# Two graph layers: biases and a diagonal added by accumulating DMAs, nearer epilogue places, four more unsplit blocks

## The diff under test

1. Layer 0's bias, layer 1's bias and layer 1's beta on the diagonal of `adj` are no longer added by VectorE. GpSimd issues DMAs that add a prepared 256 KB array from HBM to the tile in SBUF: 8 for the first bias, 8 for the second, 8 for the diagonals. ScalarE no longer builds the scaled diagonals; a new input holds them. The two constant bias tiles and their loads go.
2. Most epilogue places move nearer to the block that completes a group.
3. Four of layer 0's blocks in column J = 7 (I = 4, 2, 1, 0) are multiplied unsplit, from a new tile `last_scaled`.

```diff
-DIAGONAL_AHEAD, BETA_AHEAD = 3, 7
-COPY_OUT = 5
-RESIDUAL, STATS, MOMENTS, SHIFT = 8, 8, 9, 11
-NORMALISE, SPLIT_X1 = 12, 14
-STATS1, MOMENTS1, SHIFT1, NORMALISE1, STORE1, BIAS1 = 12, 15, 18, 20, 22, 15
+DIAGONAL_AHEAD, BETA_AHEAD, DEVIATION, BIAS_BEHIND = 2, 7, 6, 2
+COPY_OUT = 2
+RESIDUAL, STATS, MOMENTS, SHIFT = 4, 5, 6, 8
+NORMALISE, SPLIT_X1 = 10, 12
+STATS1, MOMENTS1, SHIFT1, NORMALISE1, STORE1 = 8, 10, 12, 13, 15
...
+LATE_WHOLE = {(LAST, I) for I in (4, 2, 1, 0)}
...
-        self.whole = layer == 0 and J < WHOLE
+        self.whole = layer == 0 and (J < WHOLE or (J, I) in LATE_WHOLE)
...
-        b0_sb, b1_sb = sb("b0_sb", [P, T * F]), sb("b1_sb", [P, T * F])
...
-        beta_diagonal = fold_f
...
+                pool.wait_ge(scaled_ready, t + 1)
+                pool.dma_start(feat[:, t, :], b0, accum_op=ALU.add).then_inc(biased0[t], 16)
+
+            def deviation(e):
                 pool.wait_ge(var_ready, e + 1)
                 nc.gpsimd.tensor_tensor(vareps[:, :], meanvar[:, :, 1], eps[:, :], ALU.add).then_inc(pool_step, 1)
                 if e >= 1:
...
                 pool.wait_ge(pool_step, NP + e + 1)
                 nc.gpsimd.tensor_tensor(rstd[:, :], vareps[:, :], neg_half[:, :], ALU.pow).then_inc(rstd_ready, 1)
 
+            def add_bias(e):
+                pool.wait_ge(x1_ready, e + 1)
+                pool.dma_start(feat[:, ORDER[e], :], b1, accum_op=ALU.add).then_inc(biased1[ORDER[e]], 16)
+
+            def add_beta(u):
+                pool.wait_ge(block_in[u.load.slot], u.load.arrived)
+                pool.dma_start(diagonal(u.load.slot), beta_diagonal[u.I, :, :].rearrange("p (k c) -> p k c", k=T),
+                               accum_op=ALU.add).then_inc(beta_added[u.I], 16)
+
+            for e in range(NP):
+                deviation(e)
+                if e >= BIAS_BEHIND:
+                    add_bias(e - BIAS_BEHIND)
+            betas = [u for u in flow if u.layer == 1 and u.J == u.I]
+            add_beta(betas.pop(0))
+            for e in range(NP - BIAS_BEHIND, NP):
+                add_bias(e)
+            for e in range(NP, 2 * NP):
+                while betas and betas[0].position - BETA_AHEAD <= flow[done_at[e]].position + DEVIATION:
+                    add_beta(betas.pop(0))
+                deviation(e)
...
-                    if u.J == u.I:
-                        act.wait_ge(diagonal_ready, diagonals_before(u))
+                    if u.J == u.I and u.layer == 0:
+                        act.wait_ge(diagonal_ready, u.I + 1)
+                    if u.J == u.I and u.layer == 1:
+                        act.wait_ge(beta_added[u.I], 16)
...
-                act.wait_ge(half_used, 2 * u.index + 2)
+                act.wait_ge(*(whole_used, u.index + 1) if u.whole else (half_used, 2 * u.index + 2))
...
-            def scale_diagonal(s):
-
-                if s >= 1:
-                    act.wait_ge(diagonal_ready, NP + s)
-                else:
-                    act.wait_ge(y_ready, NP - WHOLE)
-                    act.wait_ge(consts_in, 80)
-                    act.wait_ge(ident_done, 1)
-                for k in range(T):
-                    last = nc.scalar.activation(beta_diagonal[:, k * P:(k + 1) * P], ident[:, :], ACT.Copy,
-                                                scale=beta_sb[:, s * T + k:s * T + k + 1])
-                last.then_inc(beta_ready, 1)
...
-                y = scaled[:, t, :] if t < WHOLE else fold_f[:, :]
+                y = scaled[:, t, :] if t < WHOLE else fold_f[:, :] if t < LAST else last_scaled[:, :]
...
-                if t == 0:
-                    vec.wait_ge(consts_in, 80)
-                link(nc.vector.tensor_tensor(feat[:, t, :], feat[:, t, :], b0_sb[:, :], ALU.add))
+                if t >= WHOLE:
+                    vec.wait_ge(y_ready, t - WHOLE + 1)
...
+                    vec.wait_ge((biased0 if e < NP else biased1)[u.I], 16)
                     if e >= NP:
-                        vec.wait_ge(biased_ready, e - NP + 1)
...
-            def add_bias(s):
-
-                vec.wait_ge(x1_ready, NP)
-                nc.vector.tensor_tensor(feat[:, s, :], feat[:, s, :], b1_sb[:, :], ALU.add).then_inc(biased_ready, 1)
 
             def late_diagonal(u):
 
                 own = diagonal(u.load.slot)
                 vec.wait_ge(block_in[u.load.slot], u.load.arrived)
-                if u.layer == 0:
-                    added = ident_wide
-                else:
-                    vec.wait_ge(beta_ready, u.I + 1)
-                    added = beta_diagonal[:, :].rearrange("p (k c) -> p k c", k=T)
-                nc.vector.tensor_tensor(own, own, added, ALU.add).then_inc(diagonal_ready, 1)
+                nc.vector.tensor_tensor(own, own, ident_wide, ALU.add).then_inc(diagonal_ready, 1)
...
-                        if o in (STATS1, STATS1 + 2):
-                            row_stats(e, range(o - STATS1, o - STATS1 + 2))
+                        if STATS1 <= o < STATS1 + 2:
+                            row_stats(e, range(2 * (o - STATS1), 2 * (o - STATS1) + 2))
                         if o == MOMENTS1:
                             moments(e)
                         if o == SHIFT1:
                             shift_of(e)
-                    if e >= LAST and o == BIAS1:
-                        add_bias(e - LAST)
...
+                y = scaled[:, u.J, :] if u.J < WHOLE else last_scaled[:, :]
                 for k in range(T):
-                    last = nc.tensor.matmul(bank[u.I][:, :], scaled[:, u.J, k * F:(k + 1) * F],
-                                            slot_of(u.load.slot)[:, k * B:(k + 1) * B], start=opens(u.I), stop=False)
+                    last = nc.tensor.matmul(bank[u.I][:, :], y[:, k * F:(k + 1) * F],
+                                            slot_of(u.load.slot)[:, k * B:(k + 1) * B], start=opens(u.I),
+                                            stop=u.completes is not None and k == T - 1)
...
+    diagonals = np.zeros((NP, P, T, P), np.float32)
+    diagonals[:, range(P), :, range(P)] = np.asarray(L1_gnn_beta).reshape(NP, P, T).transpose(1, 0, 2)
+    arrays["beta_diagonal_in"] = diagonals.reshape(NP, P, T * P)
```

More of the change, by code:

```diff
@@ L196, in place_blocks, with two_gnn_layers @@
             last_reads(SLOTS + STAGING_SLOTS, LATE_Y_SLOTS, late_y_end))
-def two_gnn_layers(nc, x, adj, rows, w0t, b0, w1, b1, beta, out):
+def two_gnn_layers(nc, x, adj, rows, w0t, b0, w1, b1, beta, beta_diagonal, out):
     f32, f32r = mybir.dt.float32, mybir.dt.float32r
@@ L202, in two_gnn_layers @@
     program, stages, flow, load_stages, staging_waits, late_y_waits = place_blocks()
+    early_whole = 1 + max(u.index for u in [u for st in stages for u in st] + flow if u.whole and u.J < WHOLE)
     done_at = {u.completes: n for n, u in enumerate(flow) if u.completes is not None}
@@ L232, in two_gnn_layers @@
         agg = work[:, 2 * B:4 * B].rearrange("p (s c) -> p s c", s=2)
-        fold_f = sb("fold_f", [P, B])
+        fold_f, last_scaled = sb("fold_f", [P, B]), sb("last_scaled", [P, T * F])
         w0_sb, w1_sb = sb("w0_sb", [F, F]), sb("w1_sb", [F, F])
-        b0_sb, b1_sb = sb("b0_sb", [P, T * F]), sb("b1_sb", [P, T * F])
         ident = sb("ident", [P, P])
@@ L266, in two_gnn_layers @@
         normed, hi_x_ready, x1_ready = sem("normed"), sem("hi_x_ready"), sem("x1_ready")
-        beta_ready, biased_ready, scale_ready = sem("beta_ready"), sem("biased_ready"), sem("scale_ready")
+        beta_added, biased0, biased1 = ([sem(f"{n}{t}") for t in range(NP)] for n in ("beta_added", "biased0_", "biased1_"))
+        scale_ready = sem("scale_ready")
         stored = [sem(f"stored{i}") for i in range(STORES)]
@@ L303, in projected @@
             return bank[ORDER[2 + s % 2]]
-        def diagonals_before(u):
-            return u.I + 1 if u.layer == 0 and u.I < FROM_ROWS else 1 + [v for v in order_of_diagonals if v.J == v.I].index(u)
         whole_ident = ident[:, :]
         ident_wide = bass.AP(whole_ident.tensor, whole_ident.offset, [whole_ident.ap[0], [0, T], [1, P]])
-        order_of_diagonals = [u for st in stages for u in st if u.J == u.I] + [u for u in flow if u.J == u.I]
         block = ctx.enter_context(nc.Block())
@@ L343, in _ @@
                 if t == 0:
-                    sync.dma_start(b0_sb[:, :], b0).then_inc(consts_in, 16)
                     sync.dma_start(w0_sb[:, :], w0t).then_inc(consts_in, 16)
                     sync.dma_start(w1_sb[:, :], w1).then_inc(consts_in, 16)
-                    sync.dma_start(b1_sb[:, :], b1).then_inc(consts_in, 16)
                     sync.dma_start(beta_sb[:, :], beta).then_inc(consts_in, 16)
@@ L375, in _ @@
                 nc.gpsimd.tensor_tensor(dinv[:, columns(t)], power[:, :], positive[:, :], ALU.mult).then_inc(dinv_ready, 1)
-            for e in range(2 * NP):
+                pool.wait_ge(scaled_ready, t + 1)
+                pool.dma_start(feat[:, t, :], b0, accum_op=ALU.add).then_inc(biased0[t], 16)
+            def deviation(e):
```

(20 more changed lines are left out.)

## What the kernel has to compute

```python
def gnn0(X, A, W, b):
    A_hat = A + eye(4096)
    deg = sum(A_hat, axis=1)
    d = where(deg > 0, rsqrt(deg), 0)
    return ((d[:, None] * A_hat * d[None, :]) @ X) @ W.T + b

def gnn1(x, adj, kernel, bias, beta):
    scale = reciprocal(sum(adj, axis=1) + beta)
    agg = adj @ x + beta[:, None] * x
    return scale[:, None] * agg @ kernel + bias

x = layernorm(x + gnn0(x, adj, W, b))
x = layernorm(x + gnn1(x, adj, kernel, bias, beta))
```

## Where the time went without the edit

| | |
|---|---|
| median of 3 runs | 491.89 us (489.84 to 491.97) |
| profiled execution: own time, span | 491.76 us, 489.9 us |
| TensorE (PE) busy | 438.4 us, 89% of the span |
| VectorE (DVE) busy | 368.6 us, 75% |
| ScalarE (ACT) busy | 262.3 us, 54% |
| GpSimd (POOL) busy | 48.0 us, 10% |
| DMA | 161.43 MB, mean 330 GB/s |
| chain that ended last | PE 40%, DVE 25%, DMA 13%, ACT 10%, issue 6% |

### Its profile

The page is one execution under the profiler, slowest core; times in us unless marked ns, Lnnn a source line. Parts: engine busy times, 40 slices in busy tenths (PEclk is TensorE's granted clock), DMA queues, the critical chain, the costliest instruction groups (busy, mean ns, idle before and its releaser), DMA issues.

```text
span 489.9 us, 5078 instructions
## 1 busy us (share of the span) xinstructions
PE 438.4 (89%) x1784; PEld 291.4 (59%) x1784; DVE 368.6 (75%) x541; ACT 262.3 (54%) x333; POOL 48.0 (10%) x62
## 2 busy tenths in 40 slices
PE   4688979999978978998999897898999899999992
PEld 0022424444455556677767684686888787888881
DVE  0020709297899899689768897899899899989882
ACT  1000000003456077376456968987788878788852
POOL 0000000000100200001021133001010101011010
PEclk9759989999999998999999999999899999999998
DMA  8999999899995999999488687799799989996001
GB/s 339 413 423 417 423 417 421 309 423 391 418 348 203 423 415 395 425 422 415 144 285 320 253 285 258 261 360 381 270 384 355 387 323 395 356 397 260 23 1 43
DMA packets 24505, 161.43 MB, mean 330 GB/s; under 512 B 2848, under 2 KB 3104, under 8 KB 5408
## 3 DMA queue, kind: packets, MB, share of 16 engines
q1 hardware_dynamic: 23328, 159.02, 82.5%
q10 hardware_dynamic: 1152, 2.10, 1.1%
HBM read 159.01 MB, written 2.10 MB: 329 GB/s over the span
## 4 chain that ended last, share of the span: by engine, by line
PE 40%; DVE 25%; DMA 13%; ACT 10%; issue 6%; SPq 4%; POOL 1%; POOLq 0%; DVEq 0%; ACTq 0%
DVE low_blocks L545 11%; PE bank L761 9%; PE bank L776 9%; PE bank L778 9%; PE bank L777 9%; DVE work L538 6%; DMA blocks<-adj_in 5%; DMA staging_blocks<-adj_in 5%; ACT hi_a L400 5%; PE bank L830 3%; DMA blocks<-rows_in 2%; ACT work L428 2%; SPq L333 2%; PE bank L793 2%; DVE work L611 1%
## 5 line engine op out<-in xcount | busy, mean ns | idle before, releaser
L545 DVE TENSOR_TENSOR low_blocks<-blocks,hi_a 128x1024 fp32r<-128x1024 f32 x176 | 208.9, 1216 | 27.8 <-ACT hi_a L400 27.6
L400 ACT ACTIVATE hi_a<-blocks 128x1024 fp32r<-128x1024 f32 x176 | 181.7, 1055 | 54.5 <-PE bank L778 48.3
L776 PE MATMUL bank<-hi_a,hi_x 128*128 128x512 f32 x256 | 101.8, 398 | 5.9 <-DVE low_blocks L545 4.4
L778 PE MATMUL bank<-hi_a,lo_x 128*128 128x512 f32 x256 | 100.5, 392 | 0.0
L777 PE MATMUL bank<-low_blocks,hi_x 128*128 128x512 f32 x256 | 100.4, 392 | 0.0
L761 PE MATMUL bank<-blocks,scaled 128*128 128x512 f32 x208 | 91.9, 594 | 0.0
L761 PEld LDWEIGHTS bank<-blocks,scaled 128*128 128x128 f32 x208 | 39.1, 190 | 44.6 <-issue 43.3
L776 PE MATMUL bank<-hi_a,hi_y 128*128 128x512 f32 x128 | 53.1, 415 | 10.5 <-DVE low_blocks L545 6.2
L776 PEld LDWEIGHTS bank<-hi_a,hi_x 128*128 128x128 f32 x256 | 48.5, 189 | 18.6 <-DVE low_blocks L545 6.0
L778 PEld LDWEIGHTS bank<-hi_a,lo_x 128*128 128x128 f32 x256 | 48.5, 189 | 10.3
L777 PEld LDWEIGHTS bank<-low_blocks,hi_x 128*128 128x128 f32 x256 | 48.4, 189 | 9.6
(11 more groups left out here) (78 smaller groups left out, 361.7 us busy)
## 6 DMA issues: line engine op xcount, KB each, us to landing
blocks<-adj_in SPq DMA_DIRECT2D x120, 1024.0 KB, 6.9
early_blocks<-adj_in SPq DMA_DIRECT2D x12, 1024.0 KB, 14.2
staging_blocks<-adj_in SPq DMA_DIRECT2D x5, 1024.0 KB, 11.1
blocks<-rows_in SPq DMA_DIRECT2D x5, 1024.0 KB, 8.2
late_y_blocks<-adj_in SPq DMA_DIRECT2D x4, 1024.0 KB, 6.0
feat<-x_in SPq DMA_DIRECT2D x8, 256.0 KB, 13.1
out<-work ACTq DMA_DIRECT2D x8, 256.0 KB, 3.3
late_y_blocks<-rows_in SPq DMA_DIRECT2D x1, 1024.0 KB, 16.8
```

Source lines behind the costliest of these rows:

```text
L400: nc.scalar.activation(hi_a[:, half % NHI, :], slot_of(u.load.slot)[:, h * HALF:(h + 1) * HALF], ACT.Copy).then_inc(hi_ready, 1)
L545: nc.vector.tensor_tensor(low_of(u.load.slot)[:, here], slot_of(u.load.slot)[:, here], hi_a[:, half % NHI, :].bitcast(f32), ALU.subtract). ...
L776: nc.tensor.matmul(dst[:, :], hf, ha, start=start and kk == 0, stop=False)
L778: last = nc.tensor.matmul(dst[:, :], lf, ha, start=False, stop=done)
```

## Measured

The kernel now needs 1.5% more time.

The changed kernel takes 499.49 us (median of 4 runs, 493.74 to 500.26) against 491.45 us for the kernel before beside it: a ratio of 1.015, 95% interval 1.0101 to 1.0198. It is 7 to 8 us slower, where 6 us faster was forecast. Three of the four executions took 498.9 to 500.26 us, one 493.74 us; the profiled one took 498.9 us, with a span of 497.0 us.

A forecast was written before the change was run, and what follows sets the result against it. It took waits through VectorE's and ScalarE's splitting and the epilogues to hold up TensorE at the handover; 4.3 us there, 1 us in the rest of layer 1 and 1 us in early rows gave 491.9 - 6.3 = 485.6 us, range 479.5 to 491.5.

The forecast's parts named there:

- transfers priced as free: Layer 0 to 1 handover: bias adds take 5.3 us off VectorE, beta diagonals something like it; ScalarE no longer builds these.
- The early rows: Early rows, TensorE idle 4.8 us in 20 beside full VectorE: 1 us gained, some paid back through shared DMA engines.
- The handover: Layer 0 to layer 1, 260 to 350 us: some 7 of 11.4 us come back, less 2.7, so 4.3 us net.
- the dearer unsplit blocks: Four unsplit blocks before the handover: 3.43 us each on TensorE against 2.76 split, 0.67 us more each, 2.7 us.
- the rest of layer 1: Layer 1 behind the handover, where only 0.58 us of 50 are idle: 1 us gained.
- The named way to the other side: Transfers delay rstd and adjacency loads; VectorE stalls some 0.5 us at each of 16 epilogues: about 495 us; slower 0.14.

## Review

### Why the prediction was wrong

The forecast was 485.6 us, 6.3 us faster. Measured was 499.49 us, 1.5% slower than before.

**The main cause.** The beta diagonals were moved from the engines to accumulating DMAs that GpSimd issues, and the first of these landed too late: issued at 303.8 us, 13.1 us long, landed at 316.9 us, about 10 us after ScalarE wanted the block. It was issued late because it stands in GpSimd's order behind eight `rstd` steps and six bias transfers, and it was long besides. ScalarE stood 9.9 us, and TensorE waited 9.4 us and then ran 2.6 us longer at the lower clock. With the diagonals alone put back on ScalarE and VectorE the kernel took 492.41 us (ratio 1.0009), and with that one transfer issued some 20 us earlier 492.95 us (ratio 1.0013), against 1.015 for the change as made. So the diagonals' transfers cost about 1.4%, 7 us; by the two intervals it is 4 to 10 us. The hole itself is longer, 9.4 + 2.6 = 12 us. But the kernel before idled in this stretch too: idle time and low clock from 260 to 350 us are 20.7 us in the trace after (13.6 and 7.1) and 11.4 us before, 9.3 us more. And behind it layer 1 ran without any idle time of TensorE, where 2.2 us were idle from 350 to 450 us before, so some of the loss may only have been taken ahead; no run separated that.

**The step that failed: transfers priced as free.** The prediction counted what VectorE and ScalarE were spared and put no time on what replaced it. Before, VectorE added the eight diagonals in 0.68 us each, with no idle time in front of them (busy us, mean ns, idle before):

```profile
L662 DVE TENSOR_TENSOR blocks<-blocks,fold_f 128x512 f32<-128x512 f32 x8 | 5.4, 678 | 0.0
```

The transfer that does the same took 4.5 to 17.3 us to land, and 21.6 us in the run in which it was issued behind a full DMA, while ScalarE wanted that block 12.2 us after the issue. In the change as made one of the eight came too late, and it alone opened the hole. The diagonal is part of the operand that everything waits for. The second bias, which is wanted only at the residual sum far behind, could bear the same latency: nobody is seen to wait for its transfers.

**The early rows: the wrong sign.** The prediction gave 1 us of gain there, from less work on a full VectorE, with some of it paid back by shared DMA engines. With layer 0's bias by transfers as the only edit to the kernel before, the time rose by 0.78% (0.46% to 1.1%), 3.8 us; with it put back on VectorE in the kernel that already had the diagonals on the engines, the ratio fell from 1.0009 to 0.9951, 2.9 us (0.8 to 4.9 by the two intervals). The number that should have decided was there to read: before, the loads alone kept the DMA engines 94.1% busy over the first 240 us. A 256 KB transfer that adds to its target took 1.4 us of all sixteen engines (11.5 us for eight). With them the DMA was still full between 230 and 240 us (1.02, against 0.50 before), VectorE's sums waited 6.4 us for loads instead of 0.2, and the first projection of layer 0 began 2.0 us later. VectorE's spared 0.69 us per add did not make up for that.

**The handover: the gain was there, at about half the size.** The prediction wanted 7 of 11.4 us of idle time and low clock back at the handover from layer 0 to layer 1, less 2.7 us for the dearer unsplit blocks, and 1 us in the rest of layer 1: 5.3 us. With only the second bias by transfers, the nearer places and the four unsplit blocks, the kernel was 2.4 us faster than before (ratio 0.9951, 0.9925 to 0.9977); idle time there fell from 9.9 to 6.0 us and the clock loss went. So some 5.4 us came back instead of 7. From 350 to 450 us idle time fell from 2.2 to 0.5 us as well, more than the 1 us forecast. With 2.7 us paid for the blocks these readings give 4.4 us, and 2.4 us was measured; where the rest went is open. How much of the 2.4 us each of the three parts brings was not separated either: that VectorE's spared work gives it is argued, not shown. For the four unsplit blocks, with the first diagonal early, no difference was measured with or without them (ratios 1.0013 and 1.0018), so within about 2.5 us either way the 9.7 us that they spare VectorE were worth no more than TensorE's 2.7 us.

**The named way to the other side: half right.** I had feared that the transfers delay the adjacency loads and GpSimd's `rstd`, so that VectorE stalls about 0.5 us at each of 16 epilogues. The delayed loads came, in the early rows. VectorE did wait for `rstd` 11 times and 10.6 us in all (2 times and 2.7 us before), but these waits do not set the end: once the hole is past, TensorE is busy 10.00 of 10 us in every window of 10 us from 330 to 480 us. Nor are they the transfers' doing in the main: with only the second bias by transfers VectorE waited 9 times and 9.5 us, 7 of these times when the last transfer had long landed, and that kernel was faster than the one before. The wait that counted was ScalarE's, for a diagonal, and it was not named. The named 495 us was also less than what came.

**The account, back from the change as made.** The diagonals put back on the engines: 1.015 to 1.0009, 7 us. The first bias put back too: 1.0009 to 0.9951, 2.9 us, against 3.8 us where it was the only edit to the kernel before. What stays of the change gains 2.4 us. The forecast gain was there, at less than half its size; two of the three kinds of transfers cost about four times as much.

### What to carry to other kernels

An add that moves from a busy engine to an accumulating DMA has to be priced twice: by the DMA engines' time in the stretch where it runs, and by its latency under load against the time from the arrival of its target to its first use. Move the adds whose result is wanted late and where the DMA has room (here the second bias); leave on the engines those that touch an operand everything waits for, or that run in a stretch bound by loads. And look where the new DMA stands in its issuing engine's order: behind waits for other work, it is late before it starts.

### What the runs showed of the hardware that was not expected

- An accumulating transfer costs the DMA engines much more per byte than a load. With layer 0's bias by transfers as the only edit to the kernel before, these, with rows of 2 KB, took 5.5 us per MB of all sixteen engines over the first 240 us (2.10 MB, 4.8% of 240 us), the loads 2.4 us per MB (91.38 MB, 92.7%). The size of the rows alone does not explain it: the kernel's plain stores have as many packets (1152 for 2.10 MB) and took 1.1% of 497.0 us in the kernel after, 2.6 us per MB.
- The diagonals are dearer again. In the kernel after, all 24 transfers took 8.2% of 497.0 us, 40.8 us. With 11.5 us for the first bias and 11.7 us for the second (2.4% of 488.3 us in the kernel that has this one alone), 17.6 us are left for the diagonals' 2.10 MB, an estimate of 8.4 us per MB. From 345 to 497 us, where five diagonals are the only such transfers, it is 8.1 us per MB (1.31 MB, 7.0% of 152 us). They are cut into rows of 512 bytes: q0's 6528 packets less 1152 for each bias leave 4224 for them, 528 a transfer against 144.
- Their latency depends on the loads around them. For the kernel after, the line of the diagonals' issues gives:

```profile
DMA to landing us min/median/max: 4.5/13.7/17.3
```

and the line of the second bias's issues:

```profile
DMA to landing us min/median/max: 3.9/6.8/11.6
```

Two of the diagonals were under way while the DMA moved only 110 and 116 GB/s in all, and they landed in 5.5 and 4.5 us: the second, and the last, issued at 460 us as the loads ran out. Beside the other six it moved 324 to 402 GB/s: five of these took 13.1 to 17.3 us, and one 7.4 us, which is not explained.

The Trainium skill's page "DMA: Bandwidth & Descriptors", section "Anatomy of one DMA — SWDGE (gpsimd) path", gives a fit of 2.0 us plus the bytes at 436 GB/s for a transfer issued from GpSimd, an estimate of 2.6 us for 256 KB. No transfer here came near it, the quickest taking 3.9 us and the slowest 21.6; the measurement decides, and the fit says nothing of accumulation or of a DMA that is already full.
